# Seams between the stages of a two-layer attention and FFN kernel: dropped copies, spread VectorE work, early K and V

## What was changed

The row copies `x2_kept` and the index copies `idx` go: scatters and gathers read `x2` (now one buffer for all tiles) and `idx_all` in place. The renumbering of stage 2 moves from turns 0 to 6 to every second turn from turn 12, one large operation each. The rounding of the FFN weights moves from the head of stage 3 to every second turn of stage 2 from turn 42. K and V of the first two tiles of stage 3 are made ahead of its turns; their context tiles are loaded in stage 2.

```diff
# stage 1
-                if ts.has(KEEP):
-                    t, p = ts.at(KEEP)
-                    act.wait_ge(x2_done, t + 1)
-                    ge(act, sc[p], ts.lap(KEEP) * 32)
-                    act.activation(x2_kept[p][:, :], x2[p][:, :], ACT.Copy).then_inc(kept, 1)
...
-                    steps.did("idx", g.tensor_copy(idx[p][:, :], mid(idx_all, t)))
                     for k in range(2):
-                        g.indirect_dma_start(xbuf, bass.IndirectOffsetOnAxis(ap=idx[p][:, k:k + 1], axis=0), x2_kept[p][:, :], None,
-                                             bounds_check=ZERO - 1, oob_is_err=False).then_inc(sc[p], 16)
+                        g.indirect_dma_start(xbuf, bass.IndirectOffsetOnAxis(ap=idx_all[:, t, k:k + 1], axis=0), x2[:, t, :], None,
+                                             bounds_check=ZERO - 1, oob_is_err=False).then_inc(scattered, 16)
...
# stage 2
+        MOVED = 12
+        SIZED = MOVED + 30
...
+            for t in range(2):
+                sp.dma_start(cT3[t][:, :], ctxT_in[t]).then_inc(c_ld3[t], 16)
...
+                    if t == SIZED + 6:
+                        pe.wait_ge(w_sized, 2)
+                        pe.matmul(ps_h[p % 2][:, 2 * P:2 * P + 2], cst[:, C_ONES:C_ONES + P], wsum[:, :], start=True, stop=True)
...
-                if n in (2, 3, 4, 5):
-                    part = slice(NT // 2 * (n - 2), NT // 2 * (n - 1))
+                if 2 <= n < 14:
+                    k = (n - 2) // 3
+                    part = slice(NT // 2 * k, NT // 2 * (k + 1))
...
-                if ts.reg is None and 0 <= ts.const < 7:
-                    remap(ts.const)
+                if ts.const >= MOVED and (ts.const - MOVED) % 2 == 0 and (ts.const - MOVED) // 2 <= 14:
+                    remap((ts.const - MOVED) // 2)
+                if ts.const >= SIZED and (ts.const - SIZED) % 2 == 0 and (ts.const - SIZED) // 2 <= 13:
+                    rounded((ts.const - SIZED) // 2)
...
+            def rounded(n):
+
+                if n < 2:
+                    v.tensor_reduce(wsum[:, n:n + 1], wf[n][:, :], AX.X, ALU.add, apply_absolute_value=True).then_inc(w_sized, 1)
+                if 8 <= n < 14:
+                    i = (n - 8) // 3
+                    v.wait_ge(v_step, done[0])
+                    done[0] += 1
+                    if n % 3 == 2:
+                        v.tensor_scalar(wr[:, :], wf[i][:, :], wrs[:, i:i + 1], MAGIC, ALU.mult, ALU.add).then_inc(v_step, 1)
+                    if n % 3 == 0:
+                        v.tensor_scalar(wr[:, :], wr[:, :], -MAGIC, 1.0, ALU.add, ALU.min).then_inc(v_step, 1)
+                    if n % 3 == 1:
+                        v.tensor_scalar(wi[i][:, :], wr[:, :], -1.0, None, ALU.max).then_inc(v_step, 1)
# stage 3, TensorE
-            pe.wait_ge(w_sized, 1)
-            pe.matmul(ps_w[:, 2 * P:2 * P + 2], ones, wsum[:, :], start=True, stop=True).then_inc(w_mm, 1)
-            pe.wait_ge(w_rounded, 1)
...
+            for t in range(2):
+                pe.wait_ge(c_ld[t], 16)
+                for h in range(2):
+                    ge(pe, vd_done, 2 * t - 1 + h)
+                    keys(t, h)
+                values(t)
...
                     for h in range(2):
-                        ge(pe, vd_done, 2 * t - 1 + h)
+                        pe.wait_ge(vd_done, max(2 * t - 1 + h, 3 + h))
...
-                    keys(ts, 0)
+                    if t >= 2:
+                        pe.wait_ge(c_ld[p], (ts.lap(1) + 1) * 16)
+                        pe.wait_ge(q_done, 2 * t + 1)
+                        keys(t, 0)
# stage 3, ScalarE: V of tiles 0 and 1 evicted before its turns
+            for t in range(2):
+                values(t)
# stage 3, VectorE: K of tile 0 in the first turn, K of tile 1 after the norm of tile 0
+                if ts.const == -4:
+                    keys(0, 0)
+                    keys(0, 1)
...
+                    if t == 0:
+                        keys(1, 0)
+                        keys(1, 1)
# stage 3, GpSimd
-                    steps.did("idx", g.tensor_copy(idx[p][:, :], mid(idx_all, t)))
```

More of the change, by code:

```diff
@@ L222, in phase1 @@
         oT = [sb(f"p1_oT{i}", [P, 2, S]) for i in range(2)]
-        x2 = [sb(f"p1_x2{i}", [P, D]) for i in range(G)]
-        x2_kept = [sb(f"p1_x2k{i}", [P, D]) for i in range(G)]
+        x2 = sb("p1_x2", [P, NT, D])
         x2T = [sb(f"p1_x2T{i}", [D, P]) for i in range(2)]
@@ L233, in phase1 @@
         kp, kz, pos = sb("p1_kp", [P, G, 2]), sb("p1_kz", [P, G, 2]), sb("p1_pos", [P, G, 2])
-        idx = [sb(f"p1_idx{i}", [P, 2], I32) for i in range(G)]
         ps_s = ctx.enter_context(nc.psum_tensor("ps_s", [P, 2, 4, 2, S], F32))
@@ L256, in phase1 @@
         rexp_done, oh_done, rk_mm, rk_done = sem("rexp_done"), sem("oh_done"), sem("rk_mm"), sem("rk_done")
-        max_done, st2_done, sm_done, od_done, idx_done, kept, top_step, rank_step = sem("max_done"), sem("st2_done"), sem("sm_done"), sem("od_done"), sem("idx_done"), sem("kept"), sem("top_step"), sem("rank_step")
-        sc = [sem(f"scattered{i}") for i in range(G)]
+        max_done, st2_done, sm_done, od_done, idx_done, top_step, rank_step = sem("max_done"), sem("st2_done"), sem("sm_done"), sem("od_done"), sem("idx_done"), sem("top_step"), sem("rank_step")
+        scattered = sem("scattered")
         g_step, start_step, rs_step = sem("g_step"), sem("start_step"), sem("rs_step")
@@ L271, in phase1 @@
         xg = x_in.rearrange("(g t p) d -> g p t d", t=G, p=P)
-        X2, LOG, RANK, KEEP, SCAT = -5, -6, -7, -8, -10
+        X2, LOG, RANK, SCAT = -5, -6, -7, -10
         BACK, AHEAD = 10, 4
@@ L328, in turn @@
                     pe.wait_ge(xT_done, (t + 3 - LOG) if not isinstance(t, int) else min(t + 3 - LOG, NT))
-                    pe.transpose(ps_x[:, 1, :], x2[p][:, :], ident).then_inc(turned_x2, 1)
+                    pe.transpose(ps_x[:, 1, :], x2[:, t, :], ident).then_inc(turned_x2, 1)
                 if ts.has(-1):
@@ L466, in turn @@
             def turn(ts):
-                steps.turn(ts, NT, {"idx": (SCAT, 1)}, {"eps2": (-2, 1)})
+                steps.turn(ts, NT, {}, {"eps2": (-2, 1)})
                 if ts.full(-2):
@@ L487, in turn @@
                     g.wait_ge(idx_done, ts.lap(SCAT) + 1)
-                    g.wait_ge(kept, t + 1)
-                    if ts.reg is None:
+                    if t == 0:
                         g.wait_ge(zero_st, 48)
-                    ge(g, sc[p], ts.lap(SCAT) * 32)
-                    steps.did("idx", g.tensor_copy(idx[p][:, :], mid(idx_all, t)))
                     for k in range(2):
-                        g.indirect_dma_start(xbuf, bass.IndirectOffsetOnAxis(ap=idx[p][:, k:k + 1], axis=0), x2_kept[p][:, :], None,
-                                             bounds_check=ZERO - 1, oob_is_err=False).then_inc(sc[p], 16)
+                        g.indirect_dma_start(xbuf, bass.IndirectOffsetOnAxis(ap=idx_all[:, t, k:k + 1], axis=0), x2[:, t, :], None,
+                                             bounds_check=ZERO - 1, oob_is_err=False).then_inc(scattered, 16)
             turns(g, NT, BACK, AHEAD, turn, G, G)
-            for p in range(G):
-                g.wait_ge(sc[p], 32 * (NT // G))
+            g.wait_ge(scattered, 32 * NT)
         @block.vector
@@ L659, in turn @@
                     v.wait_ge(rs2_done, ts.lap(X2) + 1)
-                    ge(v, turned_x2, t - G + 1)
-                    ge(v, kept, t - G + 1)
-                    v.tensor_scalar(x2[p][:, :], mid(x_all, t), mv2[:, p, 0:1], rstd2[:, p:p + 1], ALU.subtract, ALU.mult).then_inc(x2_done, 1)
+                    v.tensor_scalar(x2[:, t, :], mid(x_all, t), mv2[:, p, 0:1], rstd2[:, p:p + 1], ALU.subtract, ALU.mult).then_inc(x2_done, 1)
                 rank(ts, 4)
@@ L737, in _, with phase2 @@
             ins.then_inc(tabled, 1)
-def phase2(nc, NT, keep, xbuf, ybuf):
+def phase2(nc, NT, ctxT_in, keep, xbuf, ybuf):
     NS = slot_tiles(NT * P)
@@ L773, in phase2 @@
         v_step = sem("v_step2")
+        wf, wi, ws, cT3, c_ld3 = keep["wf"], keep["wi"], keep["ws"], keep["cT3"], keep["c_ld3"]
+        wr, wsum, wrs = sb("p2_wr", [P, FF]), sb("p2_wsum", [P, 2]), sb("p2_wrs", [P, 2])
+        w_sized = sem("w_sized")
         wq_sum, wq_ready = sem("wq_sum"), sem("wq_ready")
@@ L906, in remap @@
                     step(v.tensor_copy(slot_f[:, :], idx_all[:, :, :]))
-                if n in (2, 3, 4, 5):
-                    part = slice(NT // 2 * (n - 2), NT // 2 * (n - 1))
+                if 2 <= n < 14:
+                    k = (n - 2) // 3
+                    part = slice(NT // 2 * k, NT // 2 * (k + 1))
                     where = behind[:, part, :]
                     wide = [P, NT // 2, 2 * X]
-                    step(v.tensor_tensor(where, slot_f[:, part].unsqueeze(2).broadcast_to(wide), edge[:, :].unsqueeze(1).broadcast_to(wide), ALU.is_ge))
-                    step(v.tensor_tensor(where, where, shift[:, :].unsqueeze(1).broadcast_to(wide), ALU.mult))
```

(117 more changed lines are left out.)

## What the kernel has to compute

```python
x = x + xattn0(layernorm(x), ctx)   # 16 heads of 8, mask |i-j| <= 64 (all of S = 64)
x = x + moe(layernorm(x))           # 16 experts, top 2, capacity 640 per expert and rank
x = x + xattn1(layernorm(x), ctx)   # 16 heads of 64
x = x + bitffn(layernorm(x))        # weights rounded to -1, 0, 1 times a scale; rows to 8 bits
# x, ctx: (64, 64, 128) float32 = 4096 tokens of 128

# the rounding of a weight
s  = clip(mean(abs(w)), EPS, None)
wq = clip(round(w / s), -1, 1) * s

# the MoE: rank of a token in its expert gives its slot; tokens are scattered to slots,
# each expert runs silu(x @ gate) * (x @ up) @ down on its slots, and the result is gathered back
```

## Where the time went without the edit

| | |
|---|---|
| median of 3 runs | 815.68 us (812.63 to 816.02) |
| the profiled execution | 814.3 us, span 812.5 us |
| TensorE busy | 659.1 us, 81% |
| VectorE busy | 616.6 us, 76% |
| ScalarE busy | 548.1 us, 67% |
| GpSimd busy | 465.9 us, 57% |
| scatters of stage 1, GpSimd | 64, 1002 ns each |
| gathers of stage 3, GpSimd | 64, 1105 ns each |

### One profiled run, no edit

One profiled execution on the slowest core, in us unless ns is written; L12 is line 12 of the kernel. 1 busy time (PEld: TensorE's weight loads), 2 busy tenths in 40 slices (PEclk: granted clock), 3 DMA queues, 4 the chain that ended last, 5 costly groups with the idle time before them and its releaser, 6 DMA issues. The chain is left out here.

```text
span 812.5 us, 24283 instructions
## 1 busy us (share of the span) xinstructions
PE 659.1 (81%) x8364; PEld 543.3 (67%) x8394; DVE 616.6 (76%) x1918; ACT 548.1 (67%) x1250; POOL 465.9 (57%) x613
## 2 busy tenths in 40 slices
PE   0589887877877513799949999999999999999975
PEld 0467676766766301587837878788888888788853
DVE  5399999999999542644456778888888888888883
ACT  0699877977975301466635577777777778777777
POOL 2434466766765662000036787888878888877550
PEclk9999988989988655899979999999999999999985
DMA  6570010110100011244421000000110001100000
GB/s 165 168 260 21 21 33 31 38 39 28 41 27 14 27 39 39 80 126 129 124 60 28 22 23 28 22 25 27 28 28 22 25 25 29 27 26 19 13 8 16
DMA packets 52238, 39.66 MB, mean 49 GB/s; under 512 B 7192, under 2 KB 48792, under 8 KB 51736
## 3 DMA queue, kind: packets, MB, share of 16 engines
q1 hardware_dynamic: 35216, 24.07, 10.1%
q0 software_dynamic: 4096, 8.40, 3.4%
q10 hardware_dynamic: 12808, 5.65, 2.5%
HBM read 25.38 MB, written 12.71 MB: 47 GB/s over the span
## 5 line engine op out<-in xcount | busy, mean ns | idle before, releaser
L484 POOL TENSOR_TENSOR p_pr<-p_pr,p_rc 128x512 f32<-128x512 f32 x64 | 68.5, 1071 | 61.8 <-DVE p_rc L609 60.6
L434 ACT ACTIVATE p_qm<-ps_q,p_bqm,cst 128x128 f32<-128x128 f32 x256 | 92.9, 468 | 0.8
L494 POOL DMA_INDIRECT slots_in<-p_x2k,p_idx x64 | 64.1, 1002 | 35.4 <-POOL p_idx L492 25.7
L1197 POOL DMA_INDIRECT p_gy<-slots_out,p_idx x64 | 70.7, 1105 | 19.1 <-issue 9.8
L1107 PEld LDWEIGHTS p_w<-l_wo,p_oT 128*128 128x128 f32 x512 | 63.3, 200 | 27.0 <-issue 25.3
L1223 POOL TENSOR_TENSOR p_vd<-p_vd,l_bv 128x1024 f32<-128x1024 f32 x32 | 75.5, 2361 | 0.0
L313 PE MATMUL ps_s<-p_kb,p_qm 128*128 128x128 f32 x512 | 73.3, 305 | 0.0
L1107 PE MATMUL p_w<-l_wo,p_oT 128*128 128x128 f32 x512 | 67.6, 288 | 4.6 <-DVE p_y L1355 4.0
L313 PEld LDWEIGHTS ps_s<-p_kb,p_qm 128*128 128x128 f32 x512 | 70.9, 222 | 0.0
L1038 PE MATMUL p_r<-p_cT,l_wk 128*128 128x128 f32 x512 | 70.3, 281 | 0.0
L1229 POOL TENSOR_TENSOR p_vb<-p_vd,p_rc 128x1024 f32<-128x1024 f32 x32 | 61.9, 1934 | 10.6 <-DVE p_rc L1379 5.7
(11 more groups left out here) (206 smaller groups left out, 1873.3 us busy)
## 6 DMA issues: line engine op xcount, KB each, us to landing
p_xe<-slots_in SPq DMA_DIRECT2D x80, 64.0 KB, 1.9
slots_out<-p_ye ACTq DMA_DIRECT2D x80, 64.0 KB, 1.8
p_cT<-in_ctx_twice SPq DMA_DIRECT2D x32, 128.0 KB, 2.1
x_all<-in_x SPq DMA_DIRECT2D x8, 256.0 KB, 6.6
p_cT<-in_ctx_turned SPq DMA_DIRECT2D x32, 64.0 KB, 1.9
out_x<-p_y SPq DMA_DIRECT2D x32, 64.0 KB, 1.5
slots_in<-p_zeros SPq DMA_DIRECT2D x1, 1024.0 KB, 5.1
gu<-in_L_ffn_gate_w SPq DMA_DIRECT2D x1, 1024.0 KB, 6.5
```

Source lines behind the costliest of these rows:

```text
L434: last = act.activation(qm[p][:, :, j, :], ps_q[:, 0, :].rearrange("p (b s) -> p b s", b=2), ACT.Identity, bias=bqm[:, j:j + 1], scale=mas ...
L484: g.tensor_tensor(probs, probs, rc[p][:, 8 * b:8 * b + 8].unsqueeze(2).broadcast_to([P, 8, S]), ALU.mult).then_inc(pr_done, 1)
L494: g.indirect_dma_start(xbuf, bass.IndirectOffsetOnAxis(ap=idx[p][:, k:k + 1], axis=0), x2_kept[p][:, :], None, bounds_check=ZERO - 1, oob_ ...
L1197: g.indirect_dma_start(gy[p][k][:, :], None, ybuf, bass.IndirectOffsetOnAxis(ap=idx[p][:, k:k + 1], axis=0)).then_inc(got[p], 16)
```

## On the chip

The kernel now needs 2.2% less time.

The changed kernel takes 795.82 us (793.17 to 798.93, six runs) against 814.08 us (812.63 to 816.02, six runs) for the kernel before: ratio 0.9775, 95% interval 0.9758 to 0.9793. The profiled executions have spans of 792.8 and 812.5 us, 19.7 us apart. The seams divide that difference.

| | before, us | after, us | difference |
|---|---|---|---|
| stage 1, to the first product of stage 2 | 316.01 | 306.93 | -9.1 |
| stage 2, to the first gather | 101.96 | 94.91 | -7.1 |
| stage 3 | 394.53 | 390.96 | -3.6 |

What follows compares the result with a forecast made beforehand. The prediction took time to be lost at serial seams between three stages, where TensorE idles, with the steady loop bound by TensorE. Its terms, 815.7 - 7 - 7 + 2 - 7, gave about 797 us, range 788 to 806.

Steps and rivals of the forecast that it cites:

- first seam: End of stage 1, where GpSimd alone issues scatters: dropping the index and row copies saves 7 us together.
- spread work: About 29 VectorE steps moved into loops where VectorE is half busy: most hide, perhaps 2 us lost in all.
- third seam: Start of stage 3: an earlier first mix, and K and V of two tiles filling idle time, save 7 us.
- 5.6 us that were forecast for the copies: End of stage 1: without index copies, the last eight tiles' back-to-back scatters save 8 x 0.7 = 5.6 us.
- 1 to 2 us: End of stage 1: without row copies on ScalarE, the last two groups' indices come 1 to 2 us sooner.
- second seam: First MoE turns of stage 2: removing twelve renumbering operations on VectorE, between products TensorE waits for, gives 7 us.
- strongest way to no gain: Spread operations delay the MoE pipeline by their whole length (14 us), early K and V hold back first Q: 816 us.
- 1.5 us for the rounding: Start of stage 3: without the rounding, the gathers set the first tile's mix, about 1.5 us sooner.

## Looking back

### Why the prediction was right in its total, and wrong in three of its terms

The prediction was 797 us and the time 795.8 us, against 814 us before. That the total holds so well is partly luck: the first seam gave more than its term and the spread work cost less, the third seam gave less, and the three errors cancel.

- **The main cause.** Three serial stretches between the stages were shortened, and most of the gain lies in the first two: 9.1 and 7.1 of the 19.7 us between the two traces. Putting back the index copies of stage 1 alone raised the time to 800.7 us, putting back the renumbering alone to 801.5 us, putting the K and V of the first two tiles of stage 3 back in their turns alone to 799.5 us. With all three back the kernel took 808.6 us, beside 796.0 us for the changed kernel and 814.6 us for the kernel before.
- **The first seam, forecast at 7 us: the mechanism was right, the size low.** The stage ended 9.1 us sooner in the trace. The copy of two indices ahead of each pair of scatters cost GpSimd 0.2 us, and the wait for it made the pause before the first scatter 0.79 us instead of 0.30 us. Without it the last eight tiles take 20.2 us instead of 26.2 us; with the copies back, 26.1 us. These 5.9 us are the 5.6 us that were forecast for the copies. The other 3 us are an earlier start of that stretch, of which the forecast had 1 to 2 us. Executions with the same stage 1 started it at 279.6 and 282.3 us (282.7 us before the change), so this part is not shown to belong to the change.
- **That a scatter does not wait for the one before** shows in the changed kernel, where a scatter follows another every 1.28 us though its data land 2.2 us (median) after the issue. The Trainium skill, Perfetto Trace Analysis, "Summary: the profiler window per engine type", says that the window shown for a DMA whose descriptors GpSimd makes ends with the last descriptor and leaves the movement of data out; the trace agrees, with 0.97 us shown and 2.2 us to landing.
- **The second seam, forecast at 7 us less 2 us for the spread operations.** The 7 us held: stage 2 got 7.1 us shorter, and in the trace with the renumbering alone put back 6.9 us longer again. The 2 us were the first mis-sized term: they measured at most 0.3 us, the lead of a tile falling from 7.3 us at the tenth to 7.0 us at the last, and 0.7 us in a second execution. A single operation of 0.72 us every second turn fits in what VectorE has free there: it still idles 0.41 us after one.
- **The third seam, forecast at 7 us, brought 3.6 us, of which 1.3 us lie behind the last scores at a higher clock.** The step that failed was to take the time that K and V of two tiles need on TensorE for the gain of the stage. The second tile's scores do come 5.0 us sooner. But TensorE then has only Q and half of K of the third tile to do before it needs the first tile's softmax, which goes through VectorE, ScalarE and GpSimd: the first product of probabilities and V waits 3.15 us, where it waited 1.80 us before. That chain takes 13.0 us from the first scores in the kernel before and 12.5 us in the changed one, so the gain there is little more than the 3.2 us by which the first scores come sooner: 3.7 us. With the K and V back in their turns, scores and product fell back together, by 3.1 and 3.6 us, and the kernel took 799.5 us.
- **The clock then took part of it.** After that wait TensorE ran at half clock, the next eight products of K lasting 1.92 us instead of 1.06 us, and by the third scores the lead is 2.3 us. This loss is not the early work's own: with the K and V back in their turns the clock fell at the same place, and in two executions with early K and V it fell on work ahead of the wait instead, where the lead at the third scores was 3.5 us.
- **The first scores themselves are held back by the early work.** The first norm is ready at 408.4 us, but TensorE turns it only at 410.85 us, behind V of the second tile, which itself waited 0.49 us for VectorE to take K out of TensorE's output buffer. That is 9.0 us after the first gather, against 6.6 us with the K and V back in their turns. The prediction had named this delay, as part of its strongest way to no gain, and given it no price of its own; it was 2.4 us.
- **The third mis-sized term was the 1.5 us for the rounding.** The first mix now waits for the gathered rows, as forecast, but that made it start only 0.6 us sooner after the first gather. With the K and V of two tiles back in their turns, even that 0.6 us did not reach the scores: 15.98 us after the first gather, against 16.04 us in the kernel before.
- **What stays open.** 5 to 6 us, the part that the three do not carry. Between the trace of the kernel before and the one with the three parts back, 2.4 us lie in stage 1, where the last eight tiles began at 282.7 and 280.3 us, 2.7 us behind the last scores (35.6 us at a clock of 0.67 against 32.9 us at 0.80), and under 1 us elsewhere. Row copies on ScalarE put back alone made stage 1 4.6 us longer in the trace and the time no longer (794.8 us). The change also drops the index copies of the gathers and eight loads of the exponential's table, five of them behind the last scores, and neither was tried alone; a stretch there of 35.6 us at a clock of 0.67 in the kernel before and one of 35.3 us at 0.66 in a kernel without those loads say that the loads bring little, and 323.9 us from the third scores to the last in both kernels say the same of the copies.

### What to carry to other kernels

In a stretch where one engine works alone, price every small instruction with the wait that it puts into that engine: here a 0.2 us copy of two integers cost 0.7 us a tile, and the copy could be left out by letting the DMA read its indices in place. Side work that must run during a pipelined loop belongs in single steps into the turns of the steady part: here twelve operations cost 5 to 7 us bunched in the first turns and almost nothing spread. Work made early to fill an idle engine gained about as much here as it moved the head of the next dependent chain, not its own length; follow the chain of the first tile to the end before counting it.

### What the runs showed that was not expected

- The start of a stretch and the length of the tail move from run to run in the same code. Four executions with the same stage 1 began the last eight tiles' scatters at 279.6, 279.9, 280.4 and 282.3 us. From the last scores to the end, the seven executions without the extra table loads took 32.8 to 32.9 us at a mean clock of 0.80, 34.3 to 34.5 us at 0.71 to 0.76, and 35.3 us at 0.66. A difference of 2 us in the total can come from there alone, which is why the parts were compared stretch by stretch.
- A wait of TensorE and the clock behind it do not go together simply. Before its first product of probabilities and V it waited 1.80 us in the kernel before, and the next eight products of K lasted 1.06 us, at full clock. With the K and V of two tiles back in their turns it waited 1.81 us, and they lasted 1.92 us, at half. In the changed kernel with the index copies back the clock had fallen ahead of the wait: sixteen products of Q lasted 3.49 us instead of 2.05 us, TensorE then waited only 1.72 us, and the K products behind the wait lasted 1.06 us. So the length of that one wait does not decide it.
